# One rank-17 term of an attention output projection, as an fp32 matmul of 17 rows or an fp32r matmul of 66, and transposes at the full array shape

### What is the reference?

```python
band = abs(j - i) <= 64
columns = where(band, Q @ K.T, 0.0)
out = softmax(columns) @ V          # over all 2048 columns
return out.reshape(B, N, 1024) @ Wo + bo
```

### Which lines change?

The rank-17 term becomes one fp32r matmul of 66 rows. Rows 15 to 31 hold r's high part, rows 32 to 48 its low part and rows 49 to 65 the high part again; g has its low part in the first group and its high part in the other two, and rows 0 to 14 of r are zero. So POOL writes r three times in one instruction, PE turns 66 columns instead of 17, ACT copies 66 rows (rounded to fp32r), and DVE then subtracts in the middle group (`rt_low`), which now releases the output projection. g's parts are made once, by ACT, DVE and three DMAs on SP's queue. `r` and `g` are cleared in full ahead of the loop. The third transpose of x is done over all 128 tokens at 128 x 128, of which 64 are used. The masks are three overlapping copies instead of four. The diff, without the band's second copy, the new names and their places in memory:

```diff
@@ -49,6 +49,8 @@
 BATCH_CHUNKS = CHUNKS // BATCH
 WIN = 2 * P
 XW = CHUNK + HALF
+
+MASK_AT = (0, WIN, P, 2 * WIN)
 BODY = 2 * PAIRS
 ITERS = CHUNKS // 2
 LAG = 3
@@ -62,6 +64,12 @@
 SLOTS = 4
 VH = HD // 2
 GROWS = HEADS + 1
+GCOPIES = 3
+
+LOW_ROWS = (32, 32 + GROWS)
+GFIRST = LOW_ROWS[0] - GROWS
+GR = LOW_ROWS[1] + GROWS
+
 XG = 4
 ROW_GROUPS = 7
 
@@ -133,11 +140,14 @@
 
             keep = {
                 "mean": sba("mean", [P, TILES]), "rstd": sba("rstd", [P, TILES]),
-                "bias_col": sba("bias_col", [P, 3 * PAIRS]), "g": sba("g", [GROWS, BATCH, E]),
-                "masks": sba("masks", [P, 4, WIN]),
-
-                "rt": sba("rt", [GROWS, CHUNK]), "r": sba("r", [P, 2, 2, GROWS]),
+                "bias_col": sba("bias_col", [P, 3 * PAIRS]), "g": sba("g", [GR, BATCH, E], F32R),
+                "masks": sba("masks", [P, 3 * WIN]),
+
+                "r": sba("r", [P, 2, 2, GR]),
             }
+            rt_at = nc.sbuf_base
+            keep["rt"] = sba("rt", [GR, CHUNK], F32R)
+            keep["bo_row"] = nc.alloc_sbuf_tensor_at("bo_row", [1, E], F32, offset=rt_at)
             keep["xn"] = sba("xn", [P, 3, E])
             for part in ("hi", "lo"):
                 keep["xnt", part] = sba(f"xnt_{part}", [P, 2, KE, XW], F32R)
@@ -239,11 +250,11 @@
                 if g == 0:
                     load_weight(sp, "v")
             load_weight(sp, "o")
-            sp.dma_start(keep["rt"][0:1, :], dram["bo"].rearrange("(a e) -> a e", a=1)).then_inc(bo_in, 16)
-            for at, kind in enumerate((0, 0, 1, 0)):
-                sp.dma_start(keep["masks"][:, at, :], dram["band"][kind]).then_inc(mask_in, 16)
+            sp.dma_start(keep["bo_row"][:, :], dram["bo"].rearrange("(a e) -> a e", a=1)).then_inc(bo_in, 16)
+            for at in range(3):
+                sp.dma_start(keep["masks"][:, at * WIN:(at + 1) * WIN], dram["band"]).then_inc(mask_in, 16)
             sp.wait_ge(bo_in, 16)
-            sp.wait_ge(mask_in, 64)
+            sp.wait_ge(mask_in, 48)
 
         @block.scalar
         def _(act):
@@ -358,8 +369,8 @@
             for k in range(KE):
                 for tile in range(2):
                     nc.tensor.transpose(ps_x[k][:, tile * P:(tile + 1) * P], xn[:, tile, k * P:(k + 1) * P], ident[:, :])
-                nc.tensor.transpose(ps_x[k][:, CHUNK:XW], xn[0:HALF, 2, k * P:(k + 1) * P],
-                                    ident[0:HALF, 0:HALF]).then_inc(x_mm, 1)
+                nc.tensor.transpose(ps_x[k][:, CHUNK:CHUNK + P], xn[:, 2, k * P:(k + 1) * P],
+                                    ident[:, :]).then_inc(x_mm, 1)
             def bank_emptied(n):
                 if n >= len(first_banks):
                     n -= len(first_banks)
@@ -460,7 +471,7 @@
 
         xsum_row, ones = y[0:1, :, :], pt[:, 0, 0:E]
         vsum_row = y[0:BATCH, :, :].rearrange("b t e -> b (t e)")
-        bo_row, last_row = rt[0:1, :], r[0:1, 1, 1, :]
+        bo_row, last_row = keep["bo_row"][:, :], keep["last_row"][:, :]
         xsum_cols = {part: keep["xsum", part][:, :, :].rearrange("p k b -> p (k b)") for part in ("hi", "lo")}
         DIAG = BATCH * PAIRS * GROWS
         diag = v[:, 3, VH:VH + DIAG]
@@ -587,8 +599,7 @@
                 cols = slice(half * P, (half + 1) * P)
                 for tile in range(2):
                     nc.tensor.transpose(ps_misc[:, tile * P:(tile + 1) * P], xn[:, tile, cols], ident[:, :])
-                nc.tensor.transpose(ps_misc[:, CHUNK:XW], xn[0:HALF, 2, cols],
-                                    ident[0:HALF, 0:HALF]).then_inc(misc_mm, 1)
+                nc.tensor.transpose(ps_misc[:, CHUNK:CHUNK + P], xn[:, 2, cols], ident[:, :]).then_inc(misc_mm, 1)
 
             def transpose_weights(st):
 
@@ -666,7 +677,7 @@
                 else:
                     pe.wait_ge(pt_a, BODY * ITERS)
                 for tile in range(2):
-                    last = nc.tensor.transpose((ps_misc if full else last_rt)[0:GROWS, tile * P:(tile + 1) * P], r[:, 1 - st.cp, tile, :],
+                    last = nc.tensor.transpose((ps_misc if full else last_rt)[0:GR, tile * P:(tile + 1) * P], r[:, 1 - st.cp, tile, :],
                                                ident[:, :])
                 last.then_inc(misc_mm, 1)
 
@@ -694,6 +705,8 @@
 
                 pe.wait_ge(rt_done, st.c)
                 pe.wait_ge(ot_lo, PAIRS * st.c)
+                if isinstance(st.c, int) and st.c == 1:
+                    pe.wait_ge(g_spread, 48)
                 batch = (st.c - 1) // BATCH_CHUNKS
                 g = keep["g"][:, :, :].rearrange("r b e -> r (b e)")[:, bass.ds(batch * E, E)]
                 for tile in range(2):
@@ -879,7 +892,7 @@
                     x_hi(st.c + 1, 1 - st.cp, X_AT.index(st.p))
                 if full and st.p == RT_AT and reached(st.c, 1):
                     act.wait_ge(misc_mm, misc_rt(st.c))
-                    nc.scalar.copy(rt[:, :], ps_misc[0:GROWS, 0:CHUNK]).then_inc(rt_done, 1)
+                    nc.scalar.copy(rt[:, :], ps_misc[0:GR, 0:CHUNK]).then_inc(rt_hi, 1)
                 if full:
 
                     act.wait_ge(proj_mm, item_count(st.c, n))
@@ -911,7 +924,7 @@
                     nc.scalar.copy(diag_part["hi"], diag).then_inc(diag_hi, 1)
                 if in_first(i) and kk == G_AT:
                     act.wait_ge(g_mm, 1)
-                    nc.scalar.copy(keep["g"][:, :, :].rearrange("r b e -> r (b e)"), ps_misc[0:GROWS, :]).then_inc(g_done, 1)
+                    nc.scalar.copy(keep["g"][0:GROWS, :, :].rearrange("r b e -> r (b e)"), ps_misc[0:GROWS, :]).then_inc(g_hi, 1)
 
             def weight_hi(i):
                 for at in range(i * GROUPS, (i + 1) * GROUPS):
@@ -992,6 +1005,13 @@
                 nc.vector.tensor_tensor(xnt["lo"][:, cp, half, :], ps_misc[:, 0:XW],
                                         xnt["hi"][:, cp, half, :].bitcast(F32), ALU.subtract).then_inc(xnt_lo, 1)
 
+            def rt_low(c, bank_now):
+
+                dve.wait_ge(rt_hi, c)
+                mid = slice(*LOW_ROWS)
+                nc.vector.tensor_tensor(rt[mid, :], bank_now[mid, 0:CHUNK], rt[mid, :].bitcast(F32),
+                                        ALU.subtract).then_inc(rt_done, 1)
+
             def values_out(bank_now, tile, half):
                 nc.vector.tensor_copy(v[:, tile % 4, half * VH:(half + 1) * VH], bank_now[:, :]).then_inc(v_done, 1)
 
@@ -1006,7 +1026,7 @@
                     tile, h = u // 2, u % 2
                     nc.vector.tensor_tensor_reduce(
                         out=s[:, slot, u, :], in0=ps_s[h][:, tile * WIN:(tile + 1) * WIN],
-                        in1=masks[:, 2 * st.cp + tile, :], scale=1.0, scalar=0.0, op0=ALU.mult, op1=ALU.max,
+                        in1=masks[:, MASK_AT[2 * st.cp + tile]:MASK_AT[2 * st.cp + tile] + WIN], scale=1.0, scalar=0.0, op0=ALU.mult, op1=ALU.max,
                         accum_out=m[:, slot, u:u + 1]).then_inc(masked, 1)
                 dve.wait_ge(masked, 4 * st.k + 4)
                 nc.vector.tensor_scalar(neg_m[:, slot, :], m[:, slot, :], -1.0, None, ALU.mult).then_inc(neg_m_done, 1)
@@ -1087,6 +1107,8 @@
                     mask(st)
                     if st.p in X_AT:
                         x_lo(st.c + 1, 1 - st.cp, X_AT.index(st.p))
+                    if st.p == RT_AT and reached(st.c, 1):
+                        rt_low(st.c, ps_misc)
 
                     dve.wait_ge(hi_done, qk_count(st.k + 1))
                     p = (st.p + 1) % PAIRS
@@ -1109,6 +1131,11 @@
                         dve.wait_ge(diag_hi, 1)
                         nc.vector.tensor_tensor(diag_part["lo"], diag, diag_part["hi"].bitcast(F32),
                                                 ALU.subtract).then_inc(diag_lo, 1)
+                    if in_first(i) and kk == G_AT:
+                        dve.wait_ge(g_hi, 1)
+                        nc.vector.tensor_tensor(y[0:GROWS, :, :].rearrange("r b e -> r (b e)"), ps_misc[0:GROWS, :],
+                                                keep["g"][0:GROWS, :, :].rearrange("r b e -> r (b e)").bitcast(F32),
+                                                ALU.subtract).then_inc(g_done, 1)
                     if st.p == 6 and reached(st.c, 1):
                         y_statistics(st.c - 1)
                     if st.p == 7 and reached(st.c, 1):
@@ -1147,6 +1174,7 @@
             weight_lo(0)
             step(ITERS, 3, full=False)
             weight_lo(1)
+            rt_low(CHUNKS, last_rt)
             weight_lo(2)
             first_statistics(1)
             y_statistics(CHUNKS - 1)
@@ -1174,9 +1202,11 @@
                 pool.wait_ge(norm_done, st.k + 1)
                 if reached(st.c, 2):
                     pool.wait_ge(rt_done, st.c - 1)
-                nc.gpsimd.tensor_tensor(r[:, st.cp, :, 2 * st.p:2 * st.p + 2],
-                                        em[:, slot, :].rearrange("p (t h) -> p t h", t=2),
-                                        inv[:, slot, :].rearrange("p (t h) -> p t h", t=2),
```

(23 more changed lines are left out.)

14 lines of the change are left out of this document (8 added, 6 removed).

### What does the profiler show before the change?

The page is one execution under the profiler, slowest core; times in us unless marked ns, Lnnn a source line. Parts: engine busy times, 40 slices in busy tenths (PEclk is TensorE's granted clock), DMA queues, the critical chain, the costliest instruction groups (busy, mean ns, idle before and its releaser), DMA issues. The chain is left out here.

```text
span 1049.2 us, 25441 instructions
## 1 busy us (share of the span) xinstructions
PE 999.3 (95%) x8093; PEld 824.6 (79%) x8093; DVE 762.5 (73%) x2957; ACT 612.1 (58%) x1915; POOL 415.5 (40%) x785
## 2 busy tenths in 40 slices
PE   5899999999999999999999999999999998899996
PEld 3477878787888788878787878788878887789895
DVE  5776686868686868686868685858585868688885
ACT  4365565655565656565656565656565757465653
POOL 3442343524253434343434342525343433153535
PEclk9999999999999999999999999999999999899999
DMA  9000000000000000000000000000000002010101
GB/s 330 16 2 3 2 3 1 3 2 6 1 3 1 6 2 3 1 6 2 3 1 6 2 3 1 5 2 3 1 5 2 2 2 91 1 40 20 40 20 41
DMA packets 15494, 17.88 MB, mean 17 GB/s; under 512 B 2905, under 2 KB 14322, under 8 KB 15346
## 3 DMA queue, kind: packets, MB, share of 16 engines
q1 hardware_dynamic: 14642, 13.91, 4.0%
q10 hardware_dynamic: 704, 2.17, 0.5%
HBM read 11.88 MB, written 4.19 MB: 15 GB/s over the span
## 5 line engine op out<-in xcount | busy, mean ns | idle before, releaser
L1182 POOL TENSOR_SCALAR s<-s,neg_em,inv 128x256 f32<-128x256 f32 x512 | 276.7, 555 | 0.1
L850 ACT ACTIVATE s<-s,neg_m 128x256 f32<-128x256 f32 x512 | 252.3, 494 | 0.0
L1177 POOL TENSOR_TENSOR r<-em,inv 128x4 f32<-128x4 f32 x128 | 25.8, 201 | 474.9 <-DVE inv L1024 474.9
L1007 DVE CUSTOM_DVE_ANT_0 s<-ps_s,masks 128x256 f32<-128x256 f32 x512 | 186.6, 420 | 23.0 <-issue 23.0
L1074 DVE COPY pt<-ps_row 128x512 f32<-128x512 f32 x128 | 87.4, 683 | 113.0 <-PE ps_row L601 112.7
L656 PE MATMUL ps_row<-pt,v 128*64 128x128 f32 (+1 forms) x1536 | 139.4, 316 | 7.9 <-ACT pt L877 7.4
L656 PEld LDWEIGHTS ps_row<-pt,v 128*64 128x64 f32 x1536 | 91.4, 136 | 58.3 <-issue 26.8
L893 ACT ACTIVATE em<-neg_m 128x4 f32<-128x4 f32 x128 | 26.3, 206 | 155.3 <-DVE neg_m L1012 154.1
L1077 DVE TENSOR_TENSOR ot_lo<-ps_row,ot_hi 128x256 fp32r<-128x256 f32 x128 | 53.6, 419 | 62.9 <-ACT ot_hi L871 62.5
L850 ACT ACTIVATION_READ_ACCUMULATOR s<-s,neg_m 128x1 f32 x512 | 95.5, 187 | 0.0
L601 PE MATMUL ps_pt<-ident,s 128*128 128x128 f32 x512 | 83.9, 286 | 9.9 <-issue 9.7
(11 more groups left out here) (258 smaller groups left out, 2535.0 us busy)
## 6 DMA issues: line engine op xcount, KB each, us to landing
x_res<-in_x SPq DMA_DIRECT2D x8, 512.0 KB, 10.2
out<-f_y SPq DMA_DIRECT2D x16, 256.0 KB, 2.1
raw_k<-in_wk ACTq DMA_DIRECT2D x1, 1024.0 KB, 7.3
raw_v<-in_wv SPq DMA_DIRECT2D x1, 1024.0 KB, 10.0
raw_q<-in_wq ACTq DMA_DIRECT2D x1, 1024.0 KB, 11.2
raw_o<-in_wo SPq DMA_DIRECT2D x1, 1024.0 KB, 10.6
f_int_gate<-in_w_gate SPq DMA_DIRECT2D x1, 768.0 KB, 4.9
f_int_up<-in_w_up SPq DMA_DIRECT2D x1, 768.0 KB, 6.7
```

The source lines that it names most:

```text
L850: last = nc.scalar.activation(s[:, slot, u, :], s[:, slot, u, :], ACT.Exp, bias=neg_m[:, slot, u:u + 1], accum_out=total[:, slot, u:u + 1])
L1007: nc.vector.tensor_tensor_reduce(out=s[:, slot, u, :], in0=ps_s[h][:, tile * WIN:(tile + 1) * WIN], in1=masks[:, 2 * st.cp + tile, :], sca ...
L1182: last = nc.gpsimd.tensor_scalar(s[:, slot, u, :], s[:, slot, u, :], neg_em[:, slot, u:u + 1], inv[:, slot, u:u + 1], ALU.add, ALU.mult)
```

### How long did it take before?

| | us |
|---|---|
| median of three runs | 1053.92 |
| lowest, highest | 1053.41, 1055.31 |
| span of the profiled execution | 1049.2 |
| busy in it: PE | 999.3 |
| DVE | 762.5 |
| ACT | 612.1 |
| POOL | 415.5 |

### What was expected?

PE, busy 95% of the span, was taken as the bound. -20.3 (term), -3.2 and -1.4 (x transposes), +0.6 (r transposes), +0.8 (start) made -23.5 us: 1053.9 to 1030.4 us, range 1027.8 to 1038.5.

### Did it help?

The edit saved 2.4% of the run time.

The changed kernel takes 1027.72 us (median of 4 runs, 1027.07 to 1028.97) against 1053.81 for the kernel before (4 runs, 1053.41 to 1055.31) on the same chip: a ratio of 0.9758, 95% interval 0.9744 to 0.9772. It is faster by 26.1 us, where the prediction has 23.5. The forecast was 1030.4 with a range of 1027.8 to 1038.5: the median lies 2.7 us under the forecast and 0.1 us under the lower end of the range. By the ratio, on the 1053.92 from which the prediction started, it would be 1028.4 and just inside.

What follows compares the result with a forecast made beforehand.

Steps and rivals of the forecast that it cites:

- The waits in p3 and p5: In chunk steps p3 and p5: PE never idle in p3; its 0.6 us wait for ACT in p5 stays unchanged.
- The term: Rank-17 term of p3's output projection: one full-height pass gains 0.70 us (tile 0) and 0.65 (tile 1), 20.3 us over 15 chunks.
- rival 1: Output projection's term: 66 rows are a shape of their own and keep late starts; 7.5 us lost, 1037.9 us; chance 0.11.
- rival 3: Output projection's term still runs as two passes; +0.12 to +0.32 us on 30 terms, 1034 to 1040 us; chance 0.03.
- The transposes of x: In p0 and p1: a full third transpose gains 0.27 us in 12 chunks (3.2) and 0.10 in 15 (1.4).
- Rival 2: p0 to p2: DVE meeting POOL in all chunks and ACT's small margin take x's gain back; +4.6, 1035.0 us; chance 0.08.
- rival 4: PE's term and x transposes: loads do not overlap at one shape; 13.0 us lost, 1043.4 us; chance 0.01.
- The transposes of r: In p2: late start stays, 66 columns loaded instead of 17; 0.04 us a chunk, +0.6 us.
- DVE's subtraction: New 17x256 operation in p2: 0.47 us fits into 0.77 us free before p3's scores, 0.30 left, no cost.
- Rival 5: p2: DVE's subtraction is held behind POOL's four products; 1.86 us a chunk, 27.9 in all, 1058.3 us; chance 0.03.
- The start: Set-up: POOL's added clears delay PE's first projection from 42.43 to near 43.2 us; +0.8 us.
- The sum against the median: Whole kernel: 23.5 us taken off the 1053.9 median, with the 4.7 us between span and median treated as untouched.

Runs made afterwards that it cites:

- the 160 bytes: Changed kernel with 160 unused bytes per partition ahead of ot (high and low parts of the attention output), restoring its old address: 1028.74 us, ratio 0.9779.
- The added operation: Changed kernel with one more 256-column DVE operation (bn_stats into an unused tile) in every step p2: 1034.06 us, ratio 0.9831.
- the 32 bytes: Kernel before with 32 unused bytes per partition ahead of ot (high and low parts of the attention output): 1058.15 us, ratio 1.0046.
- both edits: Changed kernel with the clears moved to POOL's first set-up block and the negated row maximum computed as m x (-2) + m: 1024.05 us, ratio 0.9714.

### Why the prediction came out as it did

**The bound and the cause were right.** PE's pitch sets the time, p3 held the term, and all that the term lost came off the path. The waits in p3 and p5 stood where the prediction put them; those behind the transposes of x did not.

**The term: 20.3 predicted, 20.3 measured,** and 1.8 more that is not the term's. The stretches that the prediction cuts out went from 1.058 to 0.354 us in tile 0 (822.09 to 822.44) and from 1.000 to 0.353 in tile 1 (824.94 to the second transpose): 1.35 a chunk, as forecast. Of it about half is the second pass and half the change of rows. With the 160 bytes put back, p3 and p4 gain 20.3 as a whole. That 66 rows are handled as 128 (against rival 1) is shown by the starts 0.12 apart on both sides, and one pass (against rival 3) by the single record. The other 1.8 us is a step that the prediction did not have at all: the pitch of some 45 unchanged matmuls a chunk, from 0.118 to 0.113 us, less what p3 loses in the chunks with a meeting. The 160 bytes bring that pitch back to 0.118 in tile 1 and 0.117 in tile 0, so where the tensors lie has a hand in it; that it is the only cause is not shown.

**The transposes of x: 4.6 predicted, 4.4 measured, by another route.** The prediction fixed the meetings of DVE and POOL to chunks 4, 6 and 8 and took p0's gain away there. It was p1 that paid: p0 gains 0.29 in all 15 chunks, p1 gains 0.10 in eleven and loses 0.19 to 0.34 in four, and those are other chunks (4, 8, 10, 12), since the meeting is drawn and not fixed. One execution's rows were read as the kernel's, and that 4.4 lies so near to 4.6 is luck. Rival 2 had this mechanism and a chance of 0.08; it came in four chunks, not in all, and costs 2.3 us against the other chunks, with what p3 loses in them.

**Loads at one shape overlap.** The full transposes follow each other at 0.11 in both kernels that have them, with loads of 0.14 each. The Trainium skill's rule that only another row group lets a load overlap (TensorE: Matmul & The Clock Gate, Packing small matmuls, "The mechanism") does not hold in these rows. The same section also names a background weight buffer, into which loads are pulled ahead of running matmuls; the rows fit that, and rival 4 had left it out.

**The transposes of r: +0.6 predicted, +0.6 measured.** The distance between the two moved from 0.121 to 0.136 us; that is under half of the 0.04 a chunk, the rest lies in the pitch of p2's other matmuls. The size was right, the place only in part.

**DVE's subtraction costs nothing, as predicted,** but of 0.30 us of slack there is 0.14. Against the start of p3 the key's low part begins 0.64 later (836.72 less 835.58, 815.16 less 813.38): 0.44 is the subtraction with its gap, 0.20 is DVE's work ahead of it. The added operation shows that the next 0.2 us would have been paid in full. Rival 5 had the right neighbour and the wrong size.

**The start: +0.8 predicted, +1.6 measured.** The clears and PE's idle time came out at 0.8. Yet the first projection did not start later, since PE's work ahead of the wait happened to end 0.87 earlier; that end lies between 37.7 and 39.3 us in the four profiles with the old set-up and between 37.9 and 39.0 in the eight with the changed one. The step that failed is that what follows would run as before: it ran at 1.2 GHz for some 6 us, and took 17.8 us instead of 16.2, which is the whole 1.6. One pair of executions does not price this. Over those twelve profiles the loop's first transposes start at 58.4 us on average with the old set-up (57.6 to 59.2) and at 59.9 with the changed one (58.7 to 60.7), so about 1.5 us is the change's.

**The sum against the median** was set up wrongly. The prediction took the 4.7 us between span and median for time around the span. It is 1.8; the other 2.9 is that the profiled execution was one of the quickest of its kernel (clock 0.994; of the 27 runs of this kernel on the chip of its repeat, two have a span as short). A difference of 23.5 between two single executions is therefore not the difference of medians: that is 26.1, and 25.9 in the repeat. Most of what the forecast missed lies here. What makes ordinary executions of before longer than the profiled one by 2 to 4 us, and those of the changed kernel hardly (its spans are 1025.0 to 1027.2 over 8 runs), I cannot show. The profiles of the other three kernels with the term as it was (the repeat, the 32 bytes, the full x transposes) hold what could do it: p7 with the loop's turns takes 105.3 to 105.8 us where the first profile has 104.21, two of them begin at the lower clock, and one has the two slow stretches of p0.

**A version faster than both** is the one with both edits: on one chip 1024.05 against 1027.50 for the changed kernel, all six runs below all four. Each edit alone is worth 0.6 us or less (1027.11 and 1027.57, on other chips). Its profile has no meeting and no low clock inside the loop; whether the two edits bring that about or its executions drew it, seven chunks of one profile do not tell.
